# Gated cross attention with experts: the order of work behind the last attention unit

## The diff under test

On PE, the gate half of group 3 is put ahead of the last projection, and the up half stays behind it. On DVE, the bank release moves from the second residual to the first; the splits of weights 3 to 8 move behind other work: `gated(0, 1)` and the reciprocals go ahead of weights 3, the first residual ahead of weights 4, `weighted` ahead of weights 5, and the second residual ahead of weights 6 to 8. The eight divisor loads of the last unit are issued four by SyncE and four by ScalarE, and the store of the first routing weights is issued ahead of them instead of behind them.

```diff
--- before.py
+++ after.py
@@ -267,7 +267,15 @@
                 eng.dma_start(qs[32 * r:32 * r + 32, i::4, n].bitcast(F32),
                               src[32 * i:32 * i + 32, :, :].bitcast(F32)).then_inc(qs_in[h][part], 16)
 
-    def sync(sp, load_weights, load_rest):
+    def divisor_loads(eng, u, js):
+
+        for j in js:
+            for k in range(2):
+                eng.dma_start(outputs(u)[32 * j + HD * k:32 * j + HD * (k + 1), :, :].rearrange("p g n -> p (g n)"),
+                              rden_d[j:j + 1, 2 * k * HALF:2 * (k + 1) * HALF].broadcast_to([HD, 2 * HALF]))\
+                    .then_inc(rden_in, 16)
+
+    def sync(sp, load_weights, load_rest, store_routing):
         for dst, src in ((cst[:], t["cst"][:, 0:NKEPT]), (raw[:, 1, 0:2 * P], t["cst"][:, NKEPT:NKEPT + 2 * P])):
             sp.dma_start(dst, src).then_inc(w_in, 16)
         sp.dma_start(x1[:, 0:TU, :], t["x"][0][:, 0:TU, :]).then_inc(x_first, 16)
@@ -319,7 +327,7 @@
             sp.dma_start(ks[0:96, 2 * g:2 * g + 2, :].bitcast(F32), km[:, 2 * g:2 * g + 2, 0:PAIR].bitcast(F32))\
                 .then_inc(ks_in[g], 16)
 
-        def divisors(u, h, new_keys=None):
+        def divisors(u, h, new_keys=None, last=False):
 
             kept = raws[h]
 
@@ -333,12 +341,10 @@
                 keys_out(new_keys)
             sp.wait_ge(rden_s, u + 1)
             sp.dma_start(rden_d.rearrange("j (p n) -> (j p) n", p=32), dent[:]).then_inc(rden_out, 16)
+            if last:
+                store_routing()
             sp.wait_ge(rden_out, 16 * (u + 1))
-            for j in range(4):
-                for k in range(2):
-                    sp.dma_start(outputs(u)[32 * j + HD * k:32 * j + HD * (k + 1), :, :].rearrange("p g n -> p (g n)"),
-                                 rden_d[j:j + 1, 2 * k * HALF:2 * (k + 1) * HALF].broadcast_to([HD, 2 * HALF]))\
-                        .then_inc(rden_in, 16)
+            divisor_loads(sp, u, range(2) if last else range(4))
             if new_keys is not None:
                 keys_in(new_keys)
 
@@ -392,7 +398,7 @@
         for i in range(2, B):
             x_load(i)
         batches(sp, unit)
-        divisors(2 * B - 1, 1)
+        divisors(2 * B - 1, 1, last=True)
 
     def gpsimd(pool, prepare):
         nc.gpsimd.memset(va[:], 0.0).then_inc(pool_set, 1)
@@ -626,6 +632,12 @@
             m_row(0, 0, stk)
         batches(act, unit)
         raw_out(2 * B - 1, 1, 3)
+
+        def last_divisors():
+            act.wait_ge(rden_out, 16 * 2 * B)
+            divisor_loads(act, 2 * B - 1, range(2, 4))
+
+        return last_divisors
 
     def vector(dve, prepare):
         dve.wait_ge(pool_set, 4)
@@ -857,8 +869,9 @@
             for pr in range(2):
                 residual(B - 1, 0, pr, NW0 + Y_USE[1] + pr)
 
+            unused(Y_USE[0], B, 0)
+
         def second_half():
-            unused(Y_USE[0], B, 0)
             for pr in range(2):
                 residual(B - 1, 1, pr, NW0 + Y_USE[0] + pr)
 
@@ -1217,12 +1230,15 @@
             for e in chosen:
                 sp.dma_start(wx[:, e, :], t["wx"][:, e, :]).then_inc(w_in[e], 16)
 
-        attend_sync(sp, load_weights, lambda: load_experts(range(NE1 // 2, NE1)))
-
-        def weights_out(n, first=False):
+        def weights_store(n):
 
             sp.wait_ge(cwt_s, n + 1)
             sp.dma_start(cwt_d[n % 2], cwt).then_inc(cwt_out, 16)
+
+        attend_sync(sp, load_weights, lambda: load_experts(range(NE1 // 2, NE1)), lambda: weights_store(0))
+
+        def weights_load(n, first=False):
+
             sp.wait_ge(cwt_out, 16 * (n + 1))
             for e in range(E):
                 if not (first and e < RC):
@@ -1232,7 +1248,9 @@
                     .then_inc(cwb_in[e % RC], 16)
 
         for n in range(NBLK):
-            weights_out(n, n == 0)
+            if n > 0:
+                weights_store(n)
+            weights_load(n, n == 0)
             if n > 0:
                 sp.wait_ge(fin_s, 2 * n)
                 sp.dma_start(out[n - 1], x1[:, (n - 1) * TB:n * TB, :]).then_inc(out_s, 16)
@@ -1317,13 +1335,14 @@
             if i == 19:
                 scores(0)
 
-        attend_scalar(act, prepare)
+        last_divisors = attend_scalar(act, prepare)
         scores_done(act)
         for e in range(NOWN, NE1):
             act.wait_ge(w_in[e], 16)
             nc.scalar.copy(wxh[:, e, :], wx[:, e, :]).then_inc(w_hi, 1)
             if e in (4, 6):
                 silu(0, (e - 4) // 2)
+        last_divisors()
         turns(act, item)
 
     @block.vector
@@ -1514,20 +1533,21 @@
         dve.sem_inc(h_done, R)
         routing(0, 0)
         routing(0, 1)
-        weights_lo(3)
         reciprocals_second()
         weights_in(0)
         gated(0, 0)
+        gated(0, 1)
+        weights_lo(3)
+        residual_first()
         weights_lo(4)
-        residual_first()
-        gated(0, 1)
         norm_stats(1)
         divide_second()
-        for e in range(5, NE1):
-            weights_lo(e)
         weighted(0, 0)
         weighted(0, 1)
+        weights_lo(5)
         residual_second()
+        for e in range(6, NE1):
+            weights_lo(e)
         turns(dve, item)
         residual(NBLK - 1)
 
@@ -1573,12 +1593,14 @@
                 last = nc.tensor.transpose(PM[0:E, j * P:(j + 1) * P], cw[:, j, :], ident)
             last.then_inc(ct_ps, 1)
 
-        def gate_up(k, i):
+        def gate_up(k, i, parts=range(2)):
             m = PER * k + i
             u, e = divmod(i % PER, NE1)
-            pe.wait_ge(gu_free, m + 1)
-            pe.wait_ge(w_lo, e + 1)
-            for o, out_ in ((0, PG[i % RG]), (C * I, PU[i % RG])):
+            if 0 in parts:
+                pe.wait_ge(gu_free, m + 1)
+                pe.wait_ge(w_lo, e + 1)
+            for part in parts:
+                o, out_ = ((0, PG[i % RG]), (C * I, PU[i % RG]))[part]
                 first = True
                 for c in range(C):
                     w = slice(o + c * I, o + (c + 1) * I)
@@ -1586,7 +1608,8 @@
                         last = nc.tensor.matmul(out_[:], wa[:, e, w], xa[:, u, c, :], start=first,
                                                 stop=(c == C - 1 and wa is wxh and xa is xh))
                         first = False
-            last.then_inc(gu_ps, 1)
+            if 1 in parts:
+                last.then_inc(gu_ps, 1)
 
         def down(k, i):
             m = PER * k + i
@@ -1641,8 +1664,9 @@
         weights_T(0)
         attend_first()
         gate_up(0, 2)
+        gate_up(0, 3, (0,))
         attend_finish()
-        gate_up(0, 3)
+        gate_up(0, 3, (1,))
         residual_done(pe)
         turns(pe, item)
```

## What the kernel has to compute

```python
x = x + jnp.tanh(g_xattn[0]) * _L0_xattn_ref(ctx, ctx, _layernorm(x), Wk, Wv, Wq, Wo, p_params)
x = x + jnp.tanh(g_ffn[0]) * _L0_ffn_ref(_layernorm(x), gate_w, correction_bias, Wg, Wu, Wd, Wg_s, Wu_s, Wd_s)

# attention, after the scores
attn = jax.nn.softmax(scores, axis=-1)
out = jnp.einsum('bhqk,bhkd->bhqd', attn, vh)
out = out.transpose(0, 2, 1, 3).reshape(B, Ql, EMBED) @ Wo.T

# experts: cw holds the weights of 4 of 8 experts for each row, chosen from sigmoid scores by group and rank
g = jnp.einsum('nh,ehi->eni', x, Wg)
u = jnp.einsum('nh,ehi->eni', x, Wu)
y = jnp.einsum('eni,eih->enh', jax.nn.silu(g) * u, Wd)
routed = jnp.einsum('enh,ne->nh', y, cw)
out = routed + _mlp(x, Wg_s, Wu_s, Wd_s)
```

## Baseline

| what | value |
|---|---|
| median of 3 runs | 665.16 us (663.96 to 667.67) |
| the profiled execution: its time, its span | 667.02 us, 665.2 us |
| mean granted TensorE clock of the span | 0.962 |
| PE busy | 585.5 us, 88% |
| DVE busy | 427.2 us, 64% |
| ACT busy | 291.1 us, 44% |
| PE idle ahead of the last projection (328.83 to 334.09) | 5.26 us |
| one residual of two tiles on DVE | 0.75 us |
| one gate_up group on PE (328.83 end, 325.69 start) | 3.14 us |

### Its profile

How to read it: one execution, slowest core, us unless ns; L and a number is a source line. 1 busy time by engine, 2 the same in 40 slices (tenths; PEclk the granted TensorE clock), 3 DMA queues, 4 the chain that set the end, 5 groups by cost and what they waited for, 6 DMA issues and landing times.

```text
span 665.2 us, 10536 instructions
## 1 busy us (share of the span) xinstructions
PE 585.5 (88%) x3256; PEld 457.9 (69%) x3256; DVE 427.2 (64%) x872; ACT 291.1 (44%) x549; POOL 196.5 (30%) x187
## 2 busy tenths in 40 slices
PE   4647988789879896978799999999999999999996
PEld 3525655456557563743678888888888888888885
DVE  5397658764887668764946747566475664756553
ACT  2444586446844594648424233242332423333221
POOL 4174035300560036100022332423223332333322
PEclk9777999899989899989989999999999999999999
DMA  5783435234442526262320220313102121021320
GB/s 177 174 201 94 97 69 158 57 93 89 109 105 72 123 53 152 71 217 52 83 74 27 92 68 13 100 47 94 64 18 93 47 96 64 30 82 48 96 65 32
DMA packets 43313, 58.13 MB, mean 87 GB/s; under 512 B 8368, under 2 KB 25520, under 8 KB 43248
## 3 DMA queue, kind: packets, MB, share of 16 engines
q1 hardware_dynamic: 42320, 56.16, 30.8%
q10 hardware_dynamic: 960, 1.57, 1.0%
HBM read 33.13 MB, written 6.11 MB: 59 GB/s over the span
## 4 chain that ended last, share of the span: by engine, by line
issue 50%; PE 22%; POOL 10%; DVE 10%; ACT 3%; DMA 2%; SPq 1%; ACTq 1%; POOLq 1%; DVEq 0%
POOL hl L1255 5%; PE oT L1018 3%; PE smax L953 3%; PE work L1033 2%; POOL d L458 2%; PE work L927 2%; PE oT L1022 2%; PE sT L998 2%; PE sT L997 2%; DVE mx L683 2%; DVE mx L711 2%; PE work L889 1%; SPq L339 1%; ACT ex L581 1%; DVE sx L698 1%
## 5 line engine op out<-in xcount | busy, mean ns | idle before, releaser
L1255 POOL TENSOR_TENSOR hl<-sg,hh 128x512 fp32r<-128x512 f32 x72 | 93.3, 1298 | 225.8 <-ACT hh L1300 225.8
L581 ACT ACTIVATE ex<-sT 128x512 f32<-128x512 f32 (+1 forms) x160 | 92.7, 594 | 93.0 <-PE sT L998 72.3
L1294 ACT ACTIVATE sg<-pg 128x512 f32<-128x512 f32 x72 | 43.2, 600 | 187.1 <-PE pu L1586 187.0
L1601 PE MATMUL py<-split,hh 128*128 128x256 f32 x576 | 115.3, 283 | 3.2 <-DVE x L1441 2.0
L683 DVE TENSOR_REDUCE mx<-smax 128x2 f32<-128x308 f32 x187 | 81.4, 473 | 30.7 <-PE smax L953 29.5
L1601 PEld LDWEIGHTS py<-split,hh 128*128 128x128 f32 x576 | 93.7, 189 | 9.5 <-DVE x L1441 4.4
L1586 PE MATMUL pu<-x2h,split 128*128 128x512 f32 x288 | 90.6, 396 | 0.0
L1586 PE MATMUL pg<-x2h,split 128*128 128x512 f32 x288 | 90.3, 394 | 0.0
L1601 PE MATMUL py<-split,hl 128*128 128x256 f32 x288 | 81.1, 282 | 0.0
L1429 DVE TENSOR_TENSOR sg<-cwb,sg 128x512 f32<-128x512 f32 x64 | 60.5, 947 | 11.0 <-DMA cwb<-cwt_d 8.2
L1586 PEld LDWEIGHTS pu<-x2h,split 128*128 128x128 f32 x288 | 54.1, 188 | 13.1
(11 more groups left out here) (163 smaller groups left out, 968.3 us busy)
## 6 DMA issues: line engine op xcount, KB each, us to landing
cwb<-cwt_d SPq DMA_DIRECT2D x64, 256.0 KB, 3.4
qs<-qh SPq DMA_DIRECT2D x56, 128.0 KB, 2.5
out<-x SPq DMA_DIRECT2D x8, 512.0 KB, 4.4
ks<-km SPq DMA_DIRECT2D x16, 231.0 KB, 3.5
qs<-ql SPq DMA_DIRECT2D x28, 128.0 KB, 2.5
at<-rden_d SPq DMA_DIRECT2D x56, 64.0 KB, 2.2
wx<-in_wx SPq DMA_DIRECT2D x9, 384.0 KB, 6.2
x<-in_x SPq DMA_DIRECT2D x3, 1024.0 KB, 13.7
```

Of the source, the lines that this page charges most:

```text
L581: nc.scalar.activation(ex[:, g % 2, i % 5, q0:HALF], ST[i % 2][:, q0:HALF], ACT.Exp).then_inc(exp_s, 1)
L1255: nc.gpsimd.tensor_tensor(hl[:, i % R, :], sg[:, i % R, :], hh[:, i % R, :], ALU.subtract).then_inc(hl_done, 1)
L1294: nc.scalar.activation(sg[:, i % R, :], PG[i % RG][:], ACT.Silu).then_inc(sg_s, 1)
L1601: last = nc.tensor.matmul(y, ha[:, i % R, q], wa[:, e, 2 * C * I:XW], start=(e == 0 and s == 0 and j % 2 == 0), stop=(e == NE1 - 1 and s = ...
```

## Forecast, written ahead of the run

PE was taken as the bound, busy 34.26 of 34.30 us in the expert loop. Transposes at 339.9 instead of 344.14 took 4.2 us off 665.16 us, with the loop unchanged: 661.0 us, range 659.0 to 663.2.

## Measured

Run time stayed within half a per cent, down by 0.49%.

| | before | after |
|---|---|---|
| median, 20 runs of each | 668.12 us (663.96 to 674.09) | 664.41 us (661.14 to 669.32) |
| ratio to before, 95% interval | | 0.9951 (0.9934 to 0.9968) |
| span of the profiled execution | 665.2 us | 661.3 us |
| mean granted clock of the span | 0.962 | 0.961 |

The kernel became faster by 0.49% (0.32% to 0.66%), which is 3.3 us. The three runs of before that stood at hand for the forecast have a median of 665.16 us; twenty of the same kernel have 668.12 us.

A forecast was written before the change was run, and what follows sets the result against it.

The forecast's parts named there:

- The base: Time of the kernel before that the gain was subtracted from: 665.16 us, median of three runs.
- its gain of 4.2 us: Start of the next block's transposes moved from 344.14 to 339.9 us, all of it arriving at the end.
- the loop behind is unchanged: Expert loop behind the next block's transposes: claimed to run as before, so 4.2 us off stays 4.2 us.
- the wait of about 2 us ahead of the next block's transposes: PE, through with its gate group and first down projection near 338, waits about 2 us for the transposes.
- the loop is bound by TensorE and its start moves the end: In the expert loop PE is busy 34.26 of 34.30 us, so whatever moves the loop's start moves the end.
- the bank release set the projection's start: Ahead of the last projection: operand ready at 330.80, PE started at 334.09, released by the bank release on VectorE.
- a projection of 3.6 us: Last projection after the change: 331.4 to 335.0 with PE at 2.4 GHz, against 5.99 us before.
- the divisor loads on two queues would land earlier: Ahead of the division: divisor loads on two queues land earlier, but VectorE isn't free earlier; no size given.
- the division would start at 330.1 to 331.4: Division on VectorE: one more split ahead (0.89 us) against about 0.6 us of idling and waiting that goes.
- the three splits would hold the next block's transposes to 339.9 us: Behind the second residual, near 335.8: three splits (2.7 us), then normalisation (1.38 us), transposes near 339.9 instead of 344.14.
- The forecast's way to a slower end: Early gate-row loads crowd ScalarE's queue, division near 335, clock falls, splits add: 666.5 us; slower by over 0.5% 0.04.

## Looking back

### Where the prediction held, and why it missed the time

**The main cause of the measured outcome.** Before, TensorE stood idle for 5.26 us ahead of the last projection (sixteen matmuls behind the last attention unit), though its operand was ready after about 2 us. It waited for the release of a PSUM bank, which stood too late in VectorE's program. With that release alone moved ahead, the projection started 3.1 us sooner and ran in 3.72 us instead of 5.99, and the third block of the expert loop came 4.74 us earlier, counted like all times here from the store of the last softmax sums; the timed runs had a ratio of 0.9924 (0.9889 to 0.9960). The idling also took TensorE's clock to 1.2 GHz: with the release left late and the wait only filled with matmuls whose results nobody reads, the projection took 3.69 us and the trace had 2.30 us less. By these two traces about half of the late release's price was the clock (2.3 us) and half the wait itself (2.4 us). The timed runs of the filled kernel do not show the clock's part (1.0002, 0.9971 to 1.0032).

**What the release stood behind.** In VectorE's program four weight splits of 0.89 us each and two products with gate rows stood ahead of it. It was signalled at 333.9 us, while the fourth split ran until 334.29 and before the products started, 0.1 us behind the end of the wait for the second gate rows, which had landed at 333.79. In the changed kernel with its release put back late it also came 0.2 us behind that landing (333.4 behind 333.23), and in the kernel before with its wait filled 0.1 us (336.2 behind 336.08). So the load of the gate rows was the last thing that it waited for. How early the splits alone would have let it go, no run shows.

**What went where in the full change.** It gives 3.43 us in the trace and 3.3 us in the runs, in the trace less than the release alone. Three splits now stand between the last residual and the next block's normalisation. They make TensorE wait 2.02 us for the next block's transposes, and behind that wait the granted clock is 0.50 for about 3 us. With this wait filled, 0.88 us came back; with the splits taken out from ahead of the normalisation, 2.78 us.

**Point by point.**

- The base, the step that put the time outside the range: the forecast of 661.0 us subtracts its gain of 4.2 us from 665.16 us, a median of three runs. Twenty runs of the same kernel have 668.12 us (two later series of it 670.20 and 668.48). These 3.0 us are most of the 3.4 us between the forecast and the 664.41 us measured. With the measured gain the old base would have given 661.9, inside the range of 659.0 to 663.2; with the right base even the forecast gain gives 663.9, outside it. The range covered the doubt about the gain and left out the doubt about the level.
- That "the loop behind is unchanged": the step of the mechanism that failed. The forecast saw the wait of about 2 us ahead of the next block's transposes and priced it at its length. The clock fell to 1.2 GHz behind it, which the sum put at nothing and which cost 0.9 us. Forecast were 4.2 us of gain; the trace has 3.43, and with that wait filled 4.31.
- That the loop is bound by TensorE and its start moves the end: right. The transposes came 4.49 us earlier, and 3.43 us of it arrived some 70 us later; most of the difference is the fall of the clock.
- That the bank release set the projection's start, and that the division (the product with the divisors) would set it afterwards at full clock: right. Forecast was a projection of 3.6 us, about 1 us behind TensorE's last matmul; it was 3.72 us behind a wait of 0.88 us. That the release was late because of the splits and the products ahead of it gives their order rightly, but the landing of the gate rows is what ended last.
- That the divisor loads on two queues would land earlier: wrong. Both queues had issued their four by 325.59 us, where the single queue took until 327.78 us. But a load then took 3.1 and 3.4 us (median) from issue to landing instead of 2.2, and the last one landed at 329.05 us, 12.24 us behind the softmax store, against 12.28 us before. It cost nothing either: VectorE began the division at 329.39 us, 12.58 us behind the store against 12.30.
- That the division would start at 330.1 to 331.4: too late. The forecast's own terms, 0.89 us for one more split between the inverting of the sums and the division, less 0.6 us of idling, give 329.51 + 0.3 = 329.8; with the common mark the division came at 329.8.
- That the three splits would hold the next block's transposes to 339.9 us, with a wait of about 2 us: right, at 339.25 us with 2.02 us of waiting; 0.40 us of the difference is an earlier start of the whole stretch.
- The forecast's way to a slower end, that early gate-row loads crowd the divisor loads until the division comes near 335: it did not happen. The divisor loads did take longer, but the division did not wait for them. Whether the gate-row loads or their own number in flight slowed them, no run separates.

The divisor loads before, and then in the changed kernel (KB of each, median us from issue to landing):

```profile
ex<-rden_d SPq DMA_DIRECT2D x8, 64.0 KB, 2.2
...
ex<-rden_d SPq DMA_DIRECT2D x4, 64.0 KB, 3.1
ex<-rden_d ACTq DMA_DIRECT2D x4, 64.0 KB, 3.4
```

### What to carry to other kernels

A release that costs nothing still waits for what stands ahead of it in its engine's program, and that can be another instruction's wait for a load rather than the work itself. Look for the row that ended the wait, then for what ended just ahead of that row, and put the release right behind the last use of the buffer. If an engine is the bound, price a wait on it as its length plus what the clock takes behind it: in these traces 2 us cost 2.9, and 5.26 us cost about 2.3 us more than the wait. Work taken from ahead of one wait goes somewhere: three splits moved ahead of the next wait cost 2.8 of the 6.2 us that were to be had, and gave that back once one stood between the two last residuals and two behind the normalisation. And a forecast of a time needs the level as well as the gain: here the level of three runs was 3.0 us off.

### What the runs showed of the hardware

- The length of a wait alone did not decide whether the clock fell. Behind a wait of 2.15 us it stayed at 2.4 GHz, behind one of 2.02 us (in two kernels) and one of 2.27 us it fell to 1.2 GHz; behind waits of 0.76 to 0.88 us (in four kernels) it stayed. In the changed kernel TensorE was busy 3.00 of 3.00 us both ahead of the wait and in the slow stretch. The Trainium skill, "TensorE: Matmul & The Clock Gate", Part 1, says that the activity window behind the gate is free-running, so that the moment at which the clock changes depends on where in it the work falls; the mixed outcome agrees with that, but no run here isolates it. Each kernel was profiled once, so whether a wait of this size takes the clock down in every execution stays open, and with it how far the 0.88 us that the fall behind the 2.02 us wait cost holds for the median.
- Behind the short waits the fall comes late. In the changed kernel the clock was still 0.99 from 337 to 340 us, where TensorE idled for two of the three, and 0.50 from 340 to 343 us, where it was fully busy: the slow matmuls stand behind the idling, and reading only the slice with low clock would blame the wrong work. In the long wait of 5.26 us (from 328.83 us) the clock fell inside it, and was 0.50 from 332 us on.
- A release that VectorE's sequencer signals can run ahead of VectorE's work: in three kernels it was signalled while a split or a product ahead of it was still running (at 333.9 us, where the fourth split ran until 334.29), but never ahead of a wait for a load that stood before it.
- Eight matmuls of 2.02 us in all whose results nobody reads, on the engine that bounds the kernel, made the trace 0.88 us shorter.
- Issuing eight broadcast loads took 3.57 us on one queue, and 1.70 and 1.79 us side by side on two, but all eight had landed no sooner: 12.24 us behind the softmax store against 12.28. The Trainium skill, "DMA: Bandwidth & Descriptors", "Queues, rings and completion order", says that the queues of SyncE and ScalarE run on the same 16 engines; that the issue was split here and the last landing stayed agrees with it.
- The same instructions up to the softmax store took 316.04 to 319.78 us in eight profiles, and the gap was there early: the load of the second batch was issued at 36.16 us in the changed kernel's profile and at 39.29 us in that with the late release. A difference of 3 us in the whole time needs many runs or a common mark inside the trace.
